# The norm behind a recurrent attention, its weight and its residual sum on VectorE in place of ScalarE and GpSimd

## The edit

The ScalarE application in u = 3 (`ln3.apply`) and the two GpSimd passes per row tile behind it are gone. In u = 4 VectorE runs two passes of eight `scalar_tensor_tensor` on 128x256: (y - mu) * weight, then times the inverse deviation plus the residual. GpSimd still adds the bias to the residual in u = 2, and counts that on a semaphore of its own.

```diff
-            wait_pos(dve, self.applied, 8 * n)
+        if by_apply:
+            wait_pos(dve, self.applied, 8 * n)
...
-        POST_OPS = 3 * B
+        POST_OPS = 2 * B
...
             elif u == 2:
-                ln3.coefficients_bn(dve, n, bn_buf[1])
+                ln3.coefficients_bn(dve, n, bn_buf[1], False)
+            elif u == 4:
+                dve.wait_ge(r_in, 16)
+                link = Link(dve, post_done, POST_OPS * n)
+                dve.wait_ge(ln3.found, LN_OPS * (n + 1))
+                for r in range(8):
+                    link(dve.scalar_tensor_tensor(out=xn[:, r, :], in0=xn[:, r, :], scalar=bn_buf[1][:, r, 6:7],
+                                                  in1=rowv[:, 1, :], op0=ALU.subtract, op1=ALU.mult))
+                link.wait()
+                dve.wait_ge(row_done, 8 * (n + 1))
+                for r in range(8):
+                    link(dve.scalar_tensor_tensor(out=xt[b.p][:, r, :], in0=xn[:, r, :], scalar=ln3.rs[:, r:r + 1],
+                                                  in1=xt[b.p][:, r, :], op0=ALU.mult, op1=ALU.add))
             elif u == 5:
                 dve.wait_ge(post_done, POST_OPS * (n + 1))
                 fg.ln.stats_bn(dve, n, xt[b.p], bn_buf[2])
...
-            if u == 3:
-                ln3.apply(act, b.n, xn, xn, tiles)
-            elif u == 6:
+            if u == 6:
                 fg.ln.apply(act, b.n, xn, xt[b.p], tiles)
...
             if u == 2:
                 pool.wait_ge(x1_in[p], b.landed)
                 for r in range(8):
-                    pool.tensor_tensor(xt[p][:, r, :], xt[p][:, r, :], rowv[:, 2, :], ALU.add).then_inc(post_done, 1)
-            if u == 3:
-                for r in range(8):
-                    pool.wait_ge(ln3.applied, 8 * n + r + 1)
-                    pool.tensor_tensor(xn[:, r, :], xn[:, r, :], rowv[:, 1, :], ALU.mult).then_inc(post_done, 1)
-                    pool.wait_ge(post_done, POST_OPS * n + 8 + 2 * r + 1)
-                    pool.tensor_tensor(xt[p][:, r, :], xt[p][:, r, :], xn[:, r, :], ALU.add).then_inc(post_done, 1)
+                    pool.tensor_tensor(xt[p][:, r, :], xt[p][:, r, :], rowv[:, 2, :], ALU.add).then_inc(row_done, 1)
```

More of the change, by code:

```diff
@@ L83, in stats_bn, with coefficients_bn @@
             link(dve.bn_stats(stats[:, b, 0:6], src[:, b, :]))
-    def coefficients_bn(self, dve, n, stats):
+    def coefficients_bn(self, dve, n, stats, by_apply=True):
         link = Link(dve, self.bn_done, 16 * n + 8)
@@ L1069, in build @@
         STATE_OPS = 1 + SETS
-        POST_OPS = 3 * B
+        POST_OPS = 2 * B
         ks_full, e_done, kte_full = (sem(f"p2_{k}") for k in ("ks_full", "e_done", "kte_full"))
         aligned = by_turns("p2_aligned")
-        y_in, y_done, post_done = sem("p2_y_in"), sem("p2_y_done"), sem("p2_post_done")
+        y_in, y_done, post_done, row_done = sem("p2_y_in"), sem("p2_y_done"), sem("p2_post_done"), sem("p2_row_done")
         xs_in, kg_in = by_turns("p2_xs_in"), by_turns("p2_kg_in")
```

## What the kernel has to compute

```python
x = x + 0.5 * ffn(_layernorm(x))                 # per 64 steps: c = f*c + i*g; h = tanh(x@wo.T + c@uo.T + bo)
# attention, with L2 = _layernorm(x)
static = L2 @ W.T
o_dyn  = gated_delta_rule_scan(q, k, -static, lam, beta_neg)
y      = static + o_dyn
mu, var = mean(y), mean((y - mu) ** 2)
x = x + (y - mu) * rsqrt(var + 1e-5) * o_norm_w + o_norm_b
x = x + 0.5 * ffn(_layernorm(x))
```

## Where the time went without the edit

| | |
|---|---|
| median of 3 runs | 1321.86 us (1321.67 to 1323.42) |
| profiled execution: time, span | 1317.82 us, 1316.0 us |
| TensorE (PE) busy | 1247.0 us, 95% |
| VectorE (DVE) busy | 860.3 us, 65% |
| ScalarE (ACT) busy | 665.6 us, 51% |
| GpSimd (POOL) busy | 278.8 us, 21% |
| mean granted clock of TensorE | 0.986 |

### Its profile

How to read it: one execution, slowest core, us unless ns; L and a number is a source line. 1 busy time by engine, 2 the same in 40 slices (tenths; PEclk the granted TensorE clock), 3 DMA queues, 4 the chain that set the end, 5 groups by cost and what they waited for, 6 DMA issues and landing times.

```text
span 1316.0 us, 57984 instructions
## 1 busy us (share of the span) xinstructions
PE 1247.0 (95%) x25763; PEld 1161.9 (88%) x25763; DVE 860.3 (65%) x2047; ACT 665.6 (51%) x1624; POOL 278.8 (21%) x350
## 2 busy tenths in 40 slices
PE   7999999999999999998899989999999999999997
PEld 6988899999999989888878878888899999999996
DVE  5556896868868677569667865855555646565633
ACT  3344445444454445554474556355475666665442
POOL 0113121131211310303502240230130505050500
PEclk9999999999999999999899989899999999999999
DMA  4010112112122222242225222422434233342000
GB/s 152 1 65 33 50 36 83 69 67 69 51 82 68 91 76 93 67 140 79 70 67 175 61 61 81 149 79 87 140 96 150 70 120 103 91 130 91 33 33 32
DMA packets 72425, 108.35 MB, mean 82 GB/s; under 512 B 12400, under 2 KB 49520, under 8 KB 70128
## 3 DMA queue, kind: packets, MB, share of 16 engines
q1 hardware_dynamic: 72176, 104.65, 24.8%
HBM read 53.74 MB, written 50.86 MB: 79 GB/s over the span
## 4 chain that ended last, share of the span: by engine, by line
PE 72%; DVE 11%; ACT 3%; issue 3%; POOL 1%; DVEq 0%; POOLq 0%
PE ps L485 39%; PE ps L561 7%; PE ps L918 6%; PE ps L1112 5%; PE ps L1129 4%; PE ps L724 3%; PE ps L753 2%; PE ps L442 2%; ACT gates L502 1%; DVE ln_bn L83 1%; ACT zbd L1146 1%; PE ps L901 1%; DVE fcig L529 1%; PE ps L538 1%; PE ps L889 1%
## 5 line engine op out<-in xcount | busy, mean ns | idle before, releaser
L485 PE MATMUL ps<-gates,wt 128*128 128x128 f32 x2688 | 350.4, 284 | 6.9 <-DVE gates L531 6.0
L485 PEld LDWEIGHTS ps<-gates,wt 128*128 128x128 f32 x2688 | 321.9, 195 | 18.7 <-DVE gates L531 7.7
L485 PE MATMUL ps<-ffn_rows,wt 128*128 128x128 f32 x2304 | 287.2, 279 | 5.8 <-DVE hs L575 3.7
L485 PEld LDWEIGHTS ps<-ffn_rows,wt 128*128 128x128 f32 x2304 | 271.3, 193 | 12.9 <-issue 9.4
L502 ACT ACTIVATE gates<-ps,colv 128x128 f32<-128x128 f32 x448 | 127.7, 369 | 188.6 <-PE ps L485 188.3
L529 DVE TENSOR_TENSOR fcig<-gates 128x512 f32<-128x512 f32 x112 | 83.4, 745 | 145.7 <-ACT gates L509 115.6
L1153 DVE TENSOR_TENSOR zbd<-ps,mask 64x1024 f32<-64x1024 f32 x63 | 76.4, 1213 | 113.9 <-PE ps L1129 113.9
L1215 POOL TENSOR_TENSOR ffn_rows<-ffn_rows,rowv 128x256 f32<-128x256 f32 x64 | 54.4, 885 | 329.8 <-DMA ffn_rows<-x_scratch 329.8
L1146 ACT ACTIVATE zbd<-ps,mask 32x256 f32<-32x256 f32 x252 | 103.8, 457 | 8.2 <-PE ps L1129 5.3
L918 PE MATMUL ps<-inv_cols,kv 32*32 32x32 f32 x8192 | 88.2, 193 | 12.7 <-issue 12.0
L918 PEld LDWEIGHTS ps<-inv_cols,kv 32*32 32x32 f32 x8192 | 79.1, 104 | 23.8 <-issue 17.3
(11 more groups left out here) (128 smaller groups left out, 1733.5 us busy)
## 6 DMA issues: line engine op xcount, KB each, us to landing
xs_scratch<-xs_out SPq DMA_DIRECT2D x32, 512.0 KB, 3.6
xsb<-xs_scratch SPq DMA_DIRECT2D x256, 64.0 KB
ffn_rows<-x SPq DMA_DIRECT2D x32, 256.0 KB, 3.0
x_scratch<-ffn_rows SPq DMA_DIRECT2D x32, 256.0 KB, 2.9
kg_scratch<-kg_rows SPq DMA_DIRECT2D x32, 256.0 KB
kgb<-kg_scratch SPq DMA_DIRECT2D x256, 32.0 KB, 2.3
e_scratch<-e SPq DMA_DIRECT2D x256, 32.0 KB
ffn_rows<-e_scratch SPq DMA_DIRECT2D x8, 1024.0 KB
```

The source lines that it names most:

```text
L485: mm = pe.matmul(banks[g][:, col:col + P], wt[:, w, k, m * P:(m + 1) * P], rhs, start=(x in (0, FI)), stop=(k == KT - 1 and (t == 0 or x > ...
```

## Measured

About level: a run takes 0.47% less time than it did.

| | before | after |
|---|---|---|
| median of 15 runs each | 1321.67 us (1312.72 to 1332.52) | 1315.86 us (1307.32 to 1319.94) |
| ratio, 95% interval | | 0.9953 (0.9931 to 0.9975) |
| profiled execution: time, span | 1317.82 us, 1316.0 us | 1317.10 us, 1315.3 us |
| DVE, ACT, POOL busy | 860.3, 665.6, 278.8 us | 895.9, 635.1, 182.4 us |
| mean granted clock | 0.986 | 0.985 |

The kernel became faster by 0.47%, between 0.25% and 0.69%. The two profiled executions differ by only 0.7 us; one execution of the same kernel differs from the next by several times that, as the ranges show, so the pair of spans does not carry the answer. The steps inside them do.

The account below looks back on a forecast made before the run. The prediction took TensorE, busy 95% of the span, to bound the kernel around the change. Its terms, -8 (early blocks) + 0.3 (last block) + 2 (early steps' allowance) = -5.7 us, gave 1316.2 us, range 1311.0 to 1321.0.

Parts of the forecast that it names:

- TensorE bounds, and VectorE counts only where TensorE waits for it: Around the change: TensorE is busy 95% of the span, so VectorE's speed counts only where TensorE waits for it.
- The chain is slowed by GpSimd, seven operations lose about 3 us: First two post blocks: GpSimd passes slow VectorE's 128x128 square-root chain, 0.70 against 0.29 us; seven operations lose about 3 us.
- 2.9 us of waiting and about 1 us of slow matmuls come back per block, 8 us in all: First two post blocks: TensorE's eviction wait, 2.9 us, and about 1 us of slow gate matmuls return in each; 8 us.
- A VectorE pass costs 0.35 us, 5.6 us per block: One step per block: sixteen added scalar_tensor_tensor, estimated at 0.35 us each from 128x512 operations; 5.6 us per block.
- The two early steps pay 1 us each, an allowance without a row behind it: First two blocks: the early steps also carry the key passes; 1 us allowed for each.
- Six or seven later blocks change by nothing: Steps with a hop: 4.38 us idle plus 1.2 us slack hold the 5.6 us; nothing lost or gained.
- The last block loses 1.7 us and wins 1.4, 0.3 us in all: Last block, no hops: 3.89 us idle, so 1.7 us lost; some 1.4 won from unslowed cell and statistics not waiting.
- The way to the other side: All eight blocks: passes of 0.42 us or more overrun by 1.1 us each, 9 us, about 1325 us; slower: 0.12.

## Looking back

### Why the prediction was right in the time, and where its terms were off

The prediction was 1316.2 us; 1315.86 us were measured, 0.47% under the kernel before, with an interval of 0.25% to 0.69%. **The main cause is that sixteen GpSimd passes no longer run beside VectorE's square-root chain for the keys in the first two post blocks:** the step that holds both fell from 19.3 to 14.0 us in each. With those passes left out and nothing put in their place, it was 14.34 us; with ScalarE's application cut to one column in 256 and the GpSimd passes kept, it stayed at 18.6 and 19.5 us. With the passes left out the whole kernel took 7.8 us less (4 to 12).

- *TensorE bounds, and VectorE counts only where TensorE waits for it.* Held in the main. It is 95% busy in both traces, VectorE's busy time rose by 35.6 us, and the kernel became faster.
- *The chain is slowed by GpSimd, seven operations lose about 3 us.* Held. VectorE's busy time in that step fell from 11.75 to 8.15 us for the same 18 operations, 3.6 us. An operation on 128x128 took 0.70 to 0.83 us beside GpSimd and 0.29 us without it, and each ended just behind a GpSimd pass of 0.72 to 0.80 us. When GpSimd paused for 1.86 us in the same step, the next four operations of the chain took 0.29 us each. The Trainium skill, "SBUF — State Buffer", section "Who interferes with whom", says that a VectorE instruction with two inputs in SBUF contends with a GpSimd instruction that reads SBUF. These traces agree: the products with two tensors took 0.70 us or more beside GpSimd's passes and 0.29 us without them. Two operations of the chain with one tensor were slow there as well, 0.76 and 0.65 us against 0.22 and 0.23.
- *2.9 us of waiting and about 1 us of slow matmuls come back per block, 8 us in all.* Mis-sized: 5.3 us per block, 10.6 us. Of that, 2.92 us are the wait for the late eviction. The other 2.4 us are slower matmuls behind it: over that step TensorE's clock was granted at a mean of 0.82 before, part of the step at 1.2 GHz and the rest at 2.4 GHz, and at 1.00, 2.4 GHz throughout, after. I had counted 1 us for a single group of sixteen matmuls, which alone lost 1.18 us (3.23 against 2.05), and not the 64 hop matmuls ahead of it (1.94 against 1.23 us) nor the four transposes ahead of those (1.12 against 0.69 us).
- *A VectorE pass costs 0.35 us, 5.6 us per block.* Mis-sized: 0.41 us, 6.5 us. It was worked out from little more than half of a 128x512 operation at 0.64 us. The two widths, 0.64 and 0.41 us, leave by my estimate some 0.18 us that do not shrink with the width, and halving halves this part too. The plain 128x256 product at 0.42 us was the better row; the prediction named it only for its rival.
- *The two early steps pay 1 us each, an allowance without a row behind it.* This step missed. In the second block the two steps behind the gain take 27.45 us instead of 23.12, 4.3 us; with one of the two passes left out they take 23.39. VectorE was busy 14.26 of 14.37 us in the first of them: key operations and passes together have no room there, the state product came late and TensorE waited 1.99 us. Behind the wait three groups of matmuls took 2.5 us more than elsewhere, at a granted clock of 0.76 over that step. TensorE had no other wait there, so GpSimd's pass over the keys, which had moved onto the cell update, cost it none beyond that one. In the first block TensorE waited 2.15 us at the same place and the clock stayed at 1.00. The payment reads 0.7 us against the profile before (24.98 and 24.31 us), whose clock was 0.87 there; against three kernels without the two passes in that block and with a clock of 1.00 (21.7 to 22.9 us) it is 2.0 to 3.3 us.
- *Six or seven later blocks change by nothing.* Nearly. The passes did overrun: 6.5 us against 4.38 us of idle time and 1.2 us of slack, and the step grew from 8.00 to 8.64 us although the cell state was still in time. But the steps around it shortened by more: over the later blocks 4 to 6 it is 1.0 us less in all, 210.5 against 211.5. In one execution each, leaving out GpSimd's passes alone gave 0.7 us there and cutting ScalarE's application alone 1.1 us, so the forecast that nothing is gained from their absence was off by about that. With the change in the last six blocks alone the ratio was 0.9997 (0.997 to 1.0023).
- *The last block loses 1.7 us and wins 1.4, 0.3 us in all.* Held, part by part: one step grew by 1.7 us (TensorE waits 1.58 us for the cell state), two others shrank by 1.4, and the block took 53.67 against 53.35 us.
- *The way to the other side, a pass of 0.42 us and 9 us lost over eight blocks.* The pass did cost 0.41 us, but the loss did not come, because a late block gives back in its other steps what it loses in that one.

The two errors of the early blocks have opposite signs: 2.6 us more gained, and some 3 us more paid (4.3 + 0.7 instead of 2). With -10.6, +5.0, -1.0 and +0.3 the terms of the traces make -6.3 us, or -5.0 to -3.7 with 2.0 to 3.3 us for the first block's payment; the measured medians differ by 5.8. So the time was met by terms that balanced, not by each being right: that it came within 0.4 us is luck. Two things stay open. In the first block the payment is known only to lie between 0.6 and 3.3 us. And by times alone the first two blocks are not told from the last six: with the change in the first two alone the ratio was 0.9995 (0.9959 to 1.003) and, measured again, 0.9975 (0.9948 to 1.0002), with the change in the last six 0.9997. Only the length of the steps tells them apart.

### What to carry to other kernels

GpSimd work beside VectorE is not free although each engine has its own program: look at the mean time of a short VectorE operation with and without GpSimd beside it, and ask whether a dependent chain of them falls into that stretch, as the chain pays at every link. When work moves to VectorE, add it to what VectorE already does in that very step, not in a typical one; the typical late step had 4.4 us idle and carried 6.5 us at a cost of 0.6, while the second block's step with the key operations paid seven times that. A wait that this makes on TensorE can cost as much again in slower matmuls behind it (1.99 us and 2.5 us here), though not each time. Take the price of an operation from a row with the same tile width, since half a wider one leaves out half of the part that does not depend on the width.

### What was not expected of the hardware

TensorE stands still inside a group of matmuls that waits for nothing, at the same place of the program in every kernel measured here, and for a different time in each execution: behind the 17th of 64 hop matmuls (post block 2) 1.18 us in the kernel before, 3.92 us after, 1.45 with GpSimd's passes left out, 3.09 with ScalarE on one column, and 1.72 and 3.10 in two executions of one and the same kernel, that with the change in the first two blocks alone. Sums of such waits over the second half of the trace are 17 to 22 us. They are a likely part of the scatter of one kernel's runs (1312.7 to 1332.5 us before), which is three times the effect measured here.

The traces point to what ends them. The DMA queue q8, of the kind "instruction", moves 203 packets of 16,384 bytes in each trace, one for about 254 of TensorE's 51,526 matmuls and weight loads. The packets come 6.5 us apart on average. Between 600 and 1300 us the eight traces have 72 such waits of 0.8 us or more, and 71 of them ended 1.1 to 1.6 us behind the end of a packet on q8. The wait of 3.92 us, from 836.55 to 840.47 us, has its packet from 838.27 to 839.21 us. The Trainium skill, "Runtime: NRT & Kernel Launch", section "Instruction fetch mechanics", says that the sequencer fetches its instructions block by block through a DMA queue of its own. The times agree with waits for such a fetch; no run here changed the fetch, so that this is the cause is not shown.

A wait can cost behind itself. In both early blocks before the change, the granted clock over the step with the 2.92 us wait was 0.82, and over the step behind the 1.99 us wait after the change 0.76: parts of them ran at 1.2 GHz and not at 2.4. In the step before the change the lower clock began at 637.2 us, while TensorE stood still. Where the first of these waits was gone, the step was at 1.00. It is no fixed price, though: in the first block after the change TensorE waited 2.15 us at the same place, and both that step and the next were at 1.00.
